# A layer norm taken out of its own stage and done batch by batch in the stage before it

## The diff under test

The arrays of the normalized tiles, the identity, the query weights and the transform now live across both stages. The channel attention loads the last three. For each batch but the last, VectorE sums the two tiles right after it has added the batch's output, and scales the sums one head later; ScalarE takes the squares behind the exponential of head 10 of the next batch; GpSimd computes the inverse deviation behind its head 8, which waits for these squares; VectorE normalizes the two tiles behind its head 14. For the last batch all of this stands at the end of the stage. The correlation stage loses its norm; TensorE turns the tiles at once and waits for the stage's six other loads only ahead of the projection of the values.

```diff
-        ident = sb("ident", [P, P])
+        a_ctx_t, a_k_f, a_xn, ident, a_w_q, a_dft_x = context
...
-            for dst, src in ((a_ctx_in, "c_ctx"), (a_w_k, "a_wk"), (a_dft, "a_dft_ctx")):
+            for dst, src in ((a_ctx_in, "c_ctx"), (a_w_k, "a_wk"), (a_dft, "a_dft_ctx"), (a_w_q, "a_wq"), (a_dft_x, "a_dft_x")):
...
+            def invert_deviation(b):
+
+                r = slice(2 * b, 2 * b + 2)
+                pool.wait_ge(ln_squared, b + 1)
+                nc.gpsimd.tensor_scalar(ln_rs[:, r], ln_var[:, r], 1.0 / D, EPS, ALU.mult, ALU.add).then_inc(ln_step, 1)
+                pool.wait_ge(ln_step, b + 1)
+                nc.gpsimd.tensor_tensor(ln_rs[:, r], ln_rs[:, r], norm.mhalf[:, r], ALU.pow).then_inc(ln_rs_ready, 1)
...
+                if m == 8 and b > 0:
+                    invert_deviation(b - 1)
+            invert_deviation(B - 1)
...
+            def deviations(b):
+
+                act.wait_ge(ln_mean_ready, b + 1)
+                after(act, ln_squared, b)
+                for t in range(2 * b, 2 * b + 2):
+                    ins = nc.scalar.activation(ln_squares[:, t % 2, :], x_res[:, t, :], ACT.Square, bias=ln_mean[:, t:t + 1],
+                                               accum_out=ln_var[:, t:t + 1])
+                ins.then_inc(ln_squared, 1)
...
+                if n % H == 10 and n > H:
+                    deviations(n // H - 1)
+            deviations(B - 1)
...
+                dve.wait_ge(y_added, b + 1)
+                nc.vector.tensor_reduce(ln_mean[:, 2 * b:2 * b + 2], x_b, AX_X, ALU.add).then_inc(ln_summed, 1)
+
+            def scale_mean(b):
+                r = slice(2 * b, 2 * b + 2)
+                dve.wait_ge(ln_summed, b + 1)
+                nc.vector.tensor_scalar(ln_mean[:, r], ln_mean[:, r], -1.0 / D, None, ALU.mult).then_inc(ln_mean_ready, 1)
+
+            def normalize(b):
+                dve.wait_ge(ln_mean_ready, b + 1)
+                dve.wait_ge(ln_rs_ready, b + 1)
+                for t in range(2 * b, 2 * b + 2):
+                    nc.vector.tensor_scalar(a_xn[:, t, :], x_res[:, t, :], ln_mean[:, t:t + 1], ln_rs[:, t:t + 1],
+                                            ALU.add, ALU.mult)
...
+                if n % H == LAG + 3 and n > H:
+                    scale_mean(n // H - 1)
+                if n % H == LAG + 9 and n > H:
+                    normalize(n // H - 1)
             for n in range(HEADS - 3, HEADS):
                 invert(n)
             add_y(B - 1)
+            scale_mean(B - 1)
+            normalize(B - 1)
...
-            pe.wait_ge(a_loaded, 48)
+            pe.wait_ge(a_loaded, 80)
...
-        LOADS = [(ident, "ident"), (w_q, "a_wq"), (dft_x, "a_dft_x"), (w_v, "a_wv"), (inverse, "a_inverse"),
+        LOADS = [(w_v, "a_wv"), (inverse, "a_inverse"),
...
-        @block.gpsimd
-        def _(pool):
-            norm_rsqrt(nc, pool, norm)
...
-            norm_squares(nc, act, norm, x_res[:])
...
-            norm_means(nc, dve, norm, x_res[:])
-            norm_apply(nc, dve, norm, x_res[:], xn[:])
...
-            pe.wait_ge(loaded, 16 * len(LOADS))
-            turn_tiles(nc, pe, xn, ident[:], banks, x_turned, norm.xn_ready)
+            turn_tiles(nc, pe, xn, ident[:], banks, x_turned)
...
+            pe.wait_ge(loaded, 16 * len(LOADS))
             for q in range(4):
```

More of the change, by code:

```diff
@@ L1739, in channel_attention_stage @@
         nmax, z_sum, z_inv = (sb(n, [P, DEEP, 2]) for n in ("nmax", "z_sum", "z_inv"))
-        a_ctx_t, a_k_f = context
         a_ctx_in, a_k_tok = sb("a_ctx_in", [P, TILES, D]), sb("a_k_tok", [P, 2, B * D])
+        ln_mean, ln_var, ln_rs = (sb(n, [P, TILES]) for n in ("ln_mean", "ln_var", "ln_rs"))
+        ln_squares = sb("ln_squares", [P, 2, D])
         a_w_k, a_dft = sb("a_w_k", [P, D]), sb("a_dft", [P, 2, 2, P])
@@ L1759, in channel_attention_stage @@
         pool_step, split_done = sem("pool_step"), sem("split_done")
+        ln_summed, ln_mean_ready, ln_squared, ln_step, ln_rs_ready = (sem(n) for n in (
+            "ln_summed", "ln_mean_ready", "ln_squared", "ln_step", "ln_rs_ready"))
         a_loaded, a_turned, a_ctx_ready, a_tok_done, a_tok_ready, a_f_done, a_f_ready = (sem(n) for n in (
@@ L1990, in correlation_stage @@
         sem = stage_semaphores(nc, ctx, "a_")
-        ident = sb("ident", [P, P])
-        w_q, w_v, w_o = (sb(n, [P, D]) for n in ("w_q", "w_v", "w_o"))
-        dft_x = sb("dft_x", [P, 2, 2, P])
+        w_v, w_o = (sb(n, [P, D]) for n in ("w_v", "w_o"))
         inverse = sb("inverse", [P, 3, LAGS])
@@ L1998, in correlation_stage @@
         head_cols = sb("head_cols", [P, H])
-        xn = sb("xn", [P, TILES, D])
-        norm = Norm(sb, sem, sb("squares", [P, TILES, D]))
-        ctx_t, k_f = context
+        ctx_t, k_f, xn, ident, w_q, dft_x = context
         xn_t = sb("xn_t", [P, TOK])
@@ L2396, in decoder @@
         with ExitStack() as pair:
-            context = [pair.enter_context(nc.sbuf_tensor("a_ctx_t", [P, TOK], F32)),
-                       pair.enter_context(nc.sbuf_tensor("a_k_f", [P, 2, B * D], F32))]
+            context = [pair.enter_context(nc.sbuf_tensor("a_" + name, shape, F32)) for name, shape in (
+                ("ctx_t", [P, TOK]), ("k_f", [P, 2, B * D]), ("xn", [P, TILES, D]), ("ident", [P, P]), ("w_q", [P, D]),
+                ("dft_x", [P, 2, 2, P]))]
             channel_attention_stage(nc, io, x_res, context)
```

## The program it belongs to

```python
def _layernorm(x, axis=-1, eps=1e-05):
    m = jnp.mean(x, axis=axis, keepdims=True)
    v = jnp.var(x, axis=axis, keepdims=True)
    return (x - m) / jnp.sqrt(v + eps)
...
    x = x + _L1_attn_ref(_layernorm(x, axis=-1), L1_attn_Wq, L1_attn_bq, L1_attn_Wk, L1_attn_bk, L1_attn_Wv, L1_attn_bv, L1_attn_temperature)
    x = x + _L1_xattn_ref(_layernorm(x, axis=-1), ctx_1024, ctx_1024, L1_xattn_wq, L1_xattn_wk, L1_xattn_wv, L1_xattn_wo)
...
    def _L1_xattn_ref(queries, keys, values, wq, wk, wv, wo):
        Q = (queries @ wq).reshape(Bv, Lv, H, Dh).transpose(0, 2, 3, 1)
        K = (keys @ wk).reshape(Bv, Lv, H, Dh).transpose(0, 2, 3, 1)
        V = (values @ wv).reshape(Bv, Lv, H, Dh).transpose(0, 2, 3, 1)
        corr = jnp.fft.irfft(jnp.fft.rfft(Q, axis=-1) * jnp.conj(jnp.fft.rfft(K, axis=-1)), n=Lv, axis=-1)
```

## Baseline

| what | value |
|---|---|
| median of three runs | 1857.43 us (1853.43 to 1858.12) |
| the profiled execution's own time | 1854.45 us |
| its span | 1852.7 us |
| busy share PE, DVE, ACT, POOL | 89%, 71%, 70%, 59% |
| channel attention: its first sum of the norm, and its last add, start at | 1532.23 us and 1714.25 us |
| correlation stage: its first instruction starts at | 1715.64 us |
| the stage behind it: its first instruction starts at | 1777.86 us |

### Its profile

One profiled execution on the slowest core, in us unless ns is written; L12 is line 12 of the kernel. 1 busy time (PEld: TensorE's weight loads), 2 busy tenths in 40 slices (PEclk: granted clock), 3 DMA queues, 4 the chain that ended last, 5 costly groups with the idle time before them and its releaser, 6 DMA issues. The chain is left out here.

```text
span 1852.7 us, 33870 instructions
## 1 busy us (share of the span) xinstructions
PE 1640.7 (89%) x9006; PEld 1200.1 (65%) x9008; DVE 1322.5 (71%) x2249; ACT 1298.0 (70%) x4096; POOL 1086.2 (59%) x1226
## 2 busy tenths in 40 slices
PE   5599999999999999789999999999689966999724
PEld 2456566666655666458888888878458964788613
DVE  6889989998998999636666666674423334676677
ACT  4699989998999899537777777773312225998323
POOL 1189988997999799406555565573173533332124
PEclk9599999999999999899999999999799987999855
DMA  1133323332333233310000000010224544232000
GB/s 43 40 95 104 106 92 100 104 107 86 103 107 102 85 104 106 122 55 4 9 9 9 6 4 8 6 40 2 88 94 158 201 139 106 66 86 57 22 19 23
DMA packets 75773, 130.47 MB, mean 70 GB/s; under 512 B 11027, under 2 KB 33691, under 8 KB 75275
## 3 DMA queue, kind: packets, MB, share of 16 engines
q1 hardware_dynamic: 70056, 106.81, 19.2%
q0 software_dynamic: 5600, 22.30, 3.5%
HBM read 117.69 MB, written 14.29 MB: 71 GB/s over the span
## 5 line engine op out<-in xcount | busy, mean ns | idle before, releaser
L292 POOL TENSOR_TENSOR m_work<-m_du,m_b_rows 128x1024 f32<-128x1024 f32 x256 | 600.4, 2366 | 135.6 <-DVE m_work L516 70.9
L516 DVE TENSOR_TENSOR_SCAN m_work<-m_banks,m_work 128x1024 f32<-128x1024 f32 x256 | 578.6, 2284 | 19.8 <-ACT m_banks L378 8.3
L378 ACT ACTIVATE m_banks<-m_delta,m_a_neg 128x510 f32<-128x510 f32 x512 | 363.0, 806 | 1.2 <-DVE m_work L516 1.2
L620 PEld LDWEIGHTS m_banks<-m_ident,m_work 128*128 128x128 f32 x2048 | 224.9, 142 | 145.2 <-DVE m_work L516 98.9
L620 PE MATMUL m_banks<-m_ident,m_work 128*128 128x128 f32 x2048 | 278.6, 279 | 22.2 <-DVE m_work L516 18.4
L971 ACT ACTIVATE c_e_b<-c_banks,c_nmax 128x77 f32<-128x77 f32 (+2 forms) x768 | 243.4, 342 | 72.8 <-DVE c_nmax L1074 71.9
L883 POOL TENSOR_TENSOR c_e_b<-c_e_b,c_z_inv 128x154 f32<-128x154 f32 (+2 forms) x384 | 170.2, 474 | 160.4 <-DVE c_z_inv L1083 158.4
L629 PE MATMUL m_banks<-m_hc,m_ident 128*128 128x512 f32 x512 | 263.3, 596 | 0.4
L394 ACT ACTIVATE m_hc<-m_banks,m_c_cols 128x256 f32<-128x256 f32 x512 | 244.2, 592 | 0.0
L389 ACT ACTIVATE m_hc<-m_banks,m_c_cols 128x256 f32<-128x256 f32 x388 | 196.1, 580 | 24.1 <-PE m_banks L620 24.1
L631 PE MATMUL m_banks<-m_hc,m_ident 128*128 128x512 f32 (+1 forms) x512 | 209.1, 490 | 0.0
(11 more groups left out here) (399 smaller groups left out, 2788.2 us busy)
## 6 DMA issues: line engine op xcount, KB each, us to landing
m_b_rows<-m_b_scratch SPq DMA_DIRECT2D x256, 256.0 KB, 3.1
h_v_stack<-h_piece_scratch SPq DMA_DIRECT2D x48, 96.0 KB
h_k_stack<-h_piece_scratch SPq DMA_DIRECT2D x144, 32.0 KB
c_weights<-in_c_weights SPq DMA_DIRECT2D x1, 3072.0 KB, 12.2
h_piece_scratch<-h_pieces SPq DMA_DIRECT2D x8, 384.0 KB, 2.8
e_x_sorted<-in_e_fill SPq DMA_DIRECT2D x1, 2838.0 KB
e_rows<-e_x_sorted SPq DMA_DIRECT2D x22, 129.0 KB, 3.0
e_y_back<-e_y_pairs SPq DMA_DIRECT2D x8, 256.0 KB, 4.8
```

The lines of the kernel that those rows point to most:

```text
L292: nc.gpsimd.tensor_tensor(bx[slot % 2].rearrange("p (k n) -> p k n", k=CT), du[:, :, cols], over_k(b_rows[:, slot, :]), ALU.mult).then_inc ...
L378: ins = nc.scalar.activation(time(decay[slot % 2])[:, 2 * k:2 * k + 2, 1:], time(delta[:, k, cols])[:, :, 1:], ACT.Exp, scale=a_neg[:, k, ...
L516: nc.vector.tensor_tensor_scan(state[slot], decay[slot], bx[slot], 0.0, ALU.mult, ALU.add)\
L620: ins = nc.tensor.transpose(turned_block(i)[:, k * P:(k + 1) * P], state[slot % 2][:, k * QUARTER + i * P:k * QUARTER + (i + 1) * P], iden ...
```

## Measured

New time over old: 0.9979, so close to no change.

| | before | after |
|---|---|---|
| median of 20 runs | 1856.34 us | 1852.28 us |
| lowest and highest | 1852.9 and 2542.06 us | 1849.4 and 1854.92 us |
| the profiled execution's own time | 1854.45 us | 1854.63 us |
| its span | 1852.7 us | 1852.8 us |

The ratio is 0.9979, with a 95% interval of 0.9972 to 0.9986: 4.06 us less by the medians. The 2542.06 us are one disturbed run, which the ratio leaves out.

A forecast was written before the change was run, and what follows sets the result against it. TensorE bounds the loop; at the seam it idles for loads and norm. The order's 3.4 us less 0.4, so 3, plus 1 for the clock make 4 off 1857.43: 1853.5 us, range 1849 to 1858.

The forecast's parts named there:

- The loop bears the moved work for free: Channel attention's loop: TensorE, busy all 30.00 us, sets the pace; work on other engines is free if no head is delayed.
- The way to the other side: Channel attention's loop: GpSimd holds head 9's query in seven batches, 0.8 us each; loop loses 5.6 us, kernel ends at 1859.
- The tail of the last batch, 3.4 us, and the start of the turning 4.95 us behind the last add: Seam: sum, squares, inverse deviation and two normalized tiles end near 1718.1; turning starts near 1719.2 instead of 1722.10.
- What the order wins at a low clock, 3.4 us less 0.4 for the copies: Seam: turning ends near 1723.3 instead of 1726.71, less perhaps 0.4 for copies no longer beside the last quarter: 3 us.
- What the clock adds: Seam: clock falls near 1719.3; turning at full clock would save 2 to 3 us more, given a third, 1 us average.

The follow-up runs named there:

- 26 and 15 products: Unread extra matrix products: 26 in the kernel before, ahead of the load wait, 1854.38 us; 15 in the changed kernel, behind the last head, 1848.46 us.
- 46 and 28 of them: Unread extra matrix products: 46 in the kernel before, ahead of the load wait, 1854.54 us; 28 in the changed kernel, behind the last head, 1850.36 us.

## Review

### Why the prediction was right, and where one of its steps missed

The main cause of the measured 4.06 us (1856.34 to 1852.28 us, a ratio of 0.9979, 0.9972 to 0.9986) is that the seam's two waits, for nine loads and for 16 tiles of norm, were taken away together. They overlapped, so neither was worth anything alone. With the loads moved alone the kernel took 1.0004 of the time before (0.9993 to 1.0016) and the correlation's transform started 18.23 us behind the channel attention's last add, as against 18.24. With the norm moved alone it took 1.0009 (0.9998 to 1.0019) and the transform started at 19.26. With both it started at 12.74, and by the two traces the kernel's last add came 4.37 us earlier.

*The loop bears the moved work for free.* Right. TensorE was busy for 30.00 of 30.00 us in both traces, and from the loop's first maximum to its last add it was 144.12 us before and 144.11 after; in five profiles of variants, where the loop ran shorter, it was 142.59 and 142.73 without the moved steps and 142.73 in all three with them. The slack that paid for it: VectorE went from 21.23 to 22.99 us of 30.00, GpSimd from 12.29 to 13.71. Squares between exponentials reloaded no table of ScalarE: both traces have 8 table loads. By the Trainium skill, "ScalarE: Activation LUTs", section "Table sets: the hidden batching unit", tables are loaded by named set, and cheap functions (relu, copy, identity, abs) are in every set. The traces show the like for the square beside the exponential, as far as 8 loads in each show it.

*The way to the other side.* The risk named was that GpSimd holds a head's query behind the squares and its power, 0.8 us in each of seven batches. The query came 0.5 us later than before in the trace and TensorE showed no idle time for it. The reckoning of the power, some 0.7 us on two columns from 1.01 on four and 2.90 on 16, was met with 0.70.

*The tail of the last batch, 3.4 us, and the start of the turning 4.95 us behind the last add.* Right: from the add's end to the last normalized tile it took 3.34 us, and the turning started at 4.79 instead of 7.85. The two squares, put at 1.1 us by an estimate without a row, took 0.88.

*What the order wins at a low clock, 3.4 us less 0.4 for the copies.* Too small: the earlier start gave 3.06 us and the turning in one piece 0.93, together 4.0 and not 3. For the second, the run with the norm moved alone turned the 16 tiles in 3.68 us at the low clock, where the forecast had 4 and the kernel before took 4.61. The 0.4 us did not show: VectorE's copies ran beside the turning in the changed kernel, and in both kernels the projections began 0.2 us before the turning ended. The time from there to the transform was put at no change, and it fell from 5.78 to 4.56 us, by the clock.

*What the clock adds.* This is the step that missed in mechanism as well as in size. The forecast was 3 us for the order at a low clock and then a chance of a third that the clock would not have fallen when TensorE is back, 1 us on average. It did fall, 5.1 us behind the last add in both kernels, 0.3 us after TensorE was back, and the 16 tiles took 3.39 us to turn. With extra products that held the clock high they took 1.94, and the transform started 1.7 us sooner, where the forecast had 2 to 3. But the clock came back 3.7 us after the start of the turning, where before it had taken 7.5, in which TensorE stopped once more for the norm. The projections so took 3.99 us instead of 5.22. At the transform the change had won 5.50 us and not 3 to 4. The forecast also left out the end of the stage: TensorE idles there for 9.7 us while VectorE works out the shares, the clock falls, and it came back 3.4 us into the stage's last products in the kernel before, and 5.4 us into them in the changed one. These products took 6.38 us instead of 5.37, and 0.95 us went back. That the forecast of 4 us met the measured 4.06 is in good part luck, as the two errors cancel for the most part. The forecast time, 1853.5 us, was counted from a median of three, 1857.43, that lies 1.09 us above the one of 20 runs, and so it stands 1.2 us above the measured 1852.28.

*How much is clock and how much is order.* With extra products that kept TensorE at 2.4 GHz through the seam the kernel before started the transform at 16.56 us and the changed one at 11.09. So with the clock high the order alone is worth 5.5 us there: 3.1 to 3.5 of earlier start, and the rest since turning no longer goes at the norm's pace. With the clock as it came the same 5.5 us were made up otherwise: 3.06 of earlier start, 0.93 of turning in one piece, and 1.5 that the clock gave (0.29 in the turning, 1.22 in the projections).

Holding the clock won 1.7 us at the transform in either order (18.24 to 16.56 and 12.74 to 11.09). At the kernel's last add it won 1.2 us for the old order and 3.1 for the new one, since the clock's return at the end of the stage had moved as well: the last products went from 5.37 to 5.87 us in the old order and from 6.38 to 5.24 in the new. So by the last add the change is worth 4.4 us with the clock as it comes, 6.3 with these 26 and 15 products, and 5.5 with 46 and 28 of them, which held up the turning. The changed kernel with 15 took 0.9961 of the time before (0.9949 to 0.9972), against 0.9979 without them; the kernel before with 26 took 1.0000 (0.9989 to 1.0012), so the 1.2 us stand in its trace alone. The Trainium skill, "TensorE: Matmul & The Clock Gate", Part 1, has a gate that lets TensorE run at 1.2 or 2.4 GHz by how busy it has been; the traces agree, with 0.50 and 1.00 in every window between the steps, and 1.00 throughout the seam in each run with extra products.

What stays open is why the clock came back 7.5 us after the start of the turning in one order and 3.7 in the other. The stops for the norm are one candidate. The old order with the loads moved, which stopped three times, had the clock back 15.3 us behind the last add, just as the kernel before, though it began to turn 1.16 us earlier; with the norm moved alone, and no stop, it was back 3.6 us after the start of the turning. No run varied the stops alone, and the work is not all that decides. At the end of the stage both kernels idle for 9.7 us, turn 8 tiles in 1.97 us, idle for 0.69 and start the last products, and the clock came back 6.0 us after the start of this turning in the kernel before and 8.1 us after it in the changed one. So neither the clock's gift at the seam nor its loss at the end of the stage can be counted on in another kernel.

### What to carry to other kernels

Where a stage's first product waits for transfers, look what else would end that wait: here the last load landed at 7.85 us and the norm's last tiles came at 11.3, so the longest idle time in the profile was worth nothing until the shorter one behind it was gone too. Work that moves to the end of the stage ahead delays that stage's barrier, and with it every load that is issued behind the barrier; move the loads as well. Count a gain at a seam to the end of the kernel: a share can be lost or won where the clock returns at another place in the work than it did.

### What the runs showed of the hardware that was not expected

The clock's steps follow the work, but not one to one. In the correlation stage the work moved ahead by 5.5 us, and the clock's next return only by 3.4 (from 59.7 to 56.3 us behind the last add).

The channel attention's loop took 144.1 us from its first maximum to its last add in three of the eight profiles and 142.6 to 142.7 in the other five, with and without the norm's steps in either group. TensorE ran at 1.2 GHz for 6.8 us of the loop's first 14 us in the three, and for 3.4 us in the five. By an estimate, 3.4 us more at half the clock cost 1.7 us, near the 1.4 to 1.5 by which the loops differ. Why the low clock lasts longer in some of them is not shown. The first 14 us behind the first maximum in the kernel before (144.1 us), and then in the run with the norm moved alone (142.7 us):

```profile
1570.13:1584.13 14.00, 12.06 (x54) 9.03 (x53) 8.47 (x22) 11.79 (x47) 3.42 (x10) 0.76 0.22 45
...
1571.26:1585.26 14.00, 12.06 (x61) 9.38 (x60) 9.54 (x24) 13.10 (x52) 3.84 (x12) 0.88 0.11 30
```
